# Second attention layer of a three-layer network: scores of a head pair on two 64-row halves of TensorE, and causal zeros set by GpSimd after the exponential

## What was changed

- The two heads of a pair now share a query tile, head 2k in rows 0 to 63 and head 2k+1 in rows 64 to 127, so `b_QT` has half the size. Its copies from PSUM are one on ScalarE (first half of the heads) and one on VectorE (second half), 128 rows each, in place of two on each engine of 64 rows.
- Every score matmul, for the maxima and for the exponentials, contracts over 64 rows. In the maxima, matmuls of the two heads of a pair alternate and write to different banks; their mask is now two matmuls over 64 rows of a stacked identity.
- The transposed scores have no mask. After the six items of a head pair GpSimd sets to zero what lies above the diagonal in `b_PT` ("select": two `affine_select` instructions), and `pv` waits for that in place of the exponential. The score items go by pairs, and the order of some late maxima follows.

```diff
@@ -715,6 +716,8 @@
         idf = sb("b_idf", [P, P])
         idb = sb("b_idb", [P, P], BF16)
+        idhf = sb("b_idhf", [P, 2, P])
+        idh = sb("b_idh", [P, 2, P], BF16)
         maskf = sb("b_maskf", [P, 2, P])
@@ -744,14 +747,14 @@
         r2 = sb("b_r2", [P, NC, 2, HB, DB])
         st = sb("b_st", [P, NC, 2, HB, HROW], BF16)
-        QT = sb("b_QT", [P, HB, N], BF16)
+        QT = sb("b_QT", [P, HB // 2, N], BF16)
         KT = sb("b_KT", [P, HB // 2, N], BF16)
         va = sb("b_va", [P, NC, HB, VC])
         nm = sb("b_nm", [P, 3, NC, HB])
         mb = sb("b_mb", [P, 2, NC, 2, MROW, HB // 4], BF16)
         MB = 2 * MROW * HB // 4
         mT = sb("b_mT", [MB, 2, N], BF16)
-        PT = sb("b_PT", [P, 2, HG, 1280])
+        PT = sb("b_PT", [P, 2, HG, NTI_MAX * BANK])
         oTs = sb("b_oTs", [P, NHG, N])
@@ -779,8 +782,8 @@
         MAX_ITEMS = ([(c, h, nh, 2) for c, nh in ((3, 2), (2, 2), (1, 4), (0, 8)) for h in range(0, HB // 2, nh)]
                      + [(3, h, 2, 2) for h in range(HB // 2, HB, 2)] + [(2, h, 2, 2) for h in range(HB // 2, HB - 4, 2)]
-                     + [(2, h, 1, 1) for h in range(HB - 4, HB)] + [(1, h, 2, 1) for h in range(HB // 2, HB, 2)]
-                     + [(0, h, 4, 1) for h in range(HB // 2, HB, 4)])
+                     + [(2, h, 1, 1) for h in range(HB - 4, HB)] + [(1, h, 2, 1) for h in (8, 9, 12, 13)]
+                     + [(0, h, 4, 1) for h in (8, 9)])
         NMAX = len(MAX_ITEMS)
@@ -789,6 +792,7 @@
         T_ITEMS = (((0, 0, 512),), ((1, 0, 384), (3, 384, 128)), ((2, 0, 256),))
         NTI = len(T_ITEMS)
+        NPAIR = 2 * NTI
         PT_AT = (0, 512, 1024)
@@ -832,6 +836,8 @@
             for n_ in range(HB * NTI):
                 attn("scores", i, n_)
+                if n_ % NPAIR == NPAIR - 1:
+                    attn("select", i, n_ // NPAIR)
                 if n_ < NMAX - MAX_LATE:
@@ -890,8 +896,13 @@
             sp.dma_start(X[:, 0], x1[0].rearrange("(c p) d -> p c d", p=P)).then_inc(s_x, 16)
             for dst, src in ((wb, w_qkv), (wp, w_proj), (wa, attn_w), (wn, next_w), (cosb, rope_cos), (sinb, rope_sin),
-                             (idf, ident), (maskf, causal)):
+                             (idf, ident)):
                 sp.dma_start(dst[:], src).then_inc(s_const, 16)
+            for a in range(2):
+                for r in range(2):
+                    to, of = slice(HROW * a, HROW * (a + 1)), slice(HROW * r, HROW * (r + 1))
+                    sp.dma_start(idhf[to, r, :], ident[of, :]).then_inc(s_const, 16)
+                    sp.dma_start(maskf[to, r, :], causal[of, 0, :]).then_inc(s_const, 16)
             for dst, src in ((bp, b_proj), (nb, next_b)):
@@ -913,7 +924,7 @@
                 for a in range(2):
                     row, of = HROW * a + SROW, a * (MB // 2)
-                    sp.dma_start(QT[row:row + MROW, 8 * half_ + a:8 * half_ + 8:2, :],
+                    sp.dma_start(QT[row:row + MROW, 4 * half_:4 * half_ + 4, :],
                                  mT[of:of + MB // 2, half_, :]).then_inc(s_mq, 16)
@@ -961,25 +972,27 @@
             return 2 + n_ % 2 if n_ < OVERLAP else 2 + n_ % 4
 
-        def q_rows(half_, a):
-            return (QT[HROW * a:HROW * (a + 1), 8 * half_ + a:8 * half_ + 8:2, :].rearrange("p h (c k) -> p h c k", c=NC))
-
-        def tps_rows(half_, a):
-            return tps(Q_BANKS[half_])[HROW * a:HROW * (a + 1)].rearrange("p (h c) k -> p h c k", c=NC)
+        def q_rows(half_):
+            return QT[:, 4 * half_:4 * half_ + 4, :].rearrange("p h (c k) -> p (h c) k", c=NC)
+
+        def score_item(n_):
+            hp, k, a = n_ // NPAIR, n_ % NPAIR // 2, n_ % 2
+            return 2 * hp + a, k
 
         @block.vector
         def _(dve):
             dve.wait_ge(s_const, CONSTS)
             nc.vector.tensor_copy(idb[:], idf[:]).then_inc(s_set, 1)
             nc.vector.tensor_copy(maskb[:], maskf[:]).then_inc(s_set, 1)
+            nc.vector.tensor_copy(idh[:], idhf[:]).then_inc(s_set, 1)
             nc.vector.memset(half[:], -0.5).then_inc(s_set, 1)
             dve.wait_ge(s_cT, 1)
             nc.vector.tensor_copy(cols[:], ps[:, 0, 0:NVEC]).then_inc(s_cols, 1)
 
             def fill():
-                for zero in (va, st, QT):
+                for zero in (va, st):
                     nc.vector.memset(zero[:], 0.0).then_inc(s_fill, 1)
-                dve.wait_ge(s_fill, 3)
+                dve.wait_ge(s_fill, 2)
 
@@ -1079,9 +1092,8 @@
                     nc.vector.tensor_copy(KT[:, 4 * half_:4 * half_ + 4, :].rearrange("p h (c k) -> p (h c) k", c=NC),
                                           tps(K_BANKS[half_])).then_inc(s_kTc, 1)
-                for half_ in range(2):
-                    dve.wait_ge(s_qT, i * 2 + (half_ + 1))
-                    nc.vector.tensor_copy(q_rows(half_, 1), tps_rows(half_, 1)).then_inc(s_qTo, 1)
+                dve.wait_ge(s_qT, i * 2 + 2)
+                nc.vector.tensor_copy(q_rows(1), tps(Q_BANKS[1])).then_inc(s_qTo, 1)
 
@@ -1089,8 +1101,9 @@
                 dve.wait_ge(s_S, i * NMAX + (m + 1))
                 S = ps[:, b0:b0 + banks, 0:nh // banks * w].rearrange("p b (h w) -> p b h w", w=w)
-                nc.vector.tensor_reduce(nm[:, 0, c, h:h + nh].rearrange("p (b h) -> p b h", b=banks), S,
-                                        AX.X, ALU.max, negate=True).then_inc(s_Sc, 1)
+                to = (nm[:, 0, c, h:h + nh].rearrange("p (h b) -> p b h", b=2) if banks == 2
+                      else nm[:, 0, c, h:h + 2 * nh - 1:2].unsqueeze(1))
+                nc.vector.tensor_reduce(to, S, AX.X, ALU.max, negate=True).then_inc(s_Sc, 1)
 
@@ -1185,6 +1198,16 @@
                     pool.nop(nofuse=True)
                     nc.gpsimd.tensor_tensor(X[:, i], X[:, i], bp[:].unsqueeze(1).broadcast_to([P, NC, D]), ALU.add).then_inc(s_xb, 1)
+                elif part == "select":
+                    G, k0 = m // 2, m % 2 * 2
+                    blocks = PT[:, G % 2, k0:k0 + 2, :].rearrange("p h (b x) -> p h b x", x=BANK)
+                    first, last = blocks[:, :, :, 0:P], blocks[:, :, 1, BANK - P:BANK]
+                    pool.wait_ge(s_Tc, i * (HB * NTI) + (m + 1) * NPAIR)
+                    pool.nop(nofuse=True)
+                    nc.gpsimd.affine_select(first, first, pattern=[[0, 2], [0, NTI], [1, P]], compare_op=ALU.is_ge, fill=0.0,
+                                            base=0, channel_multiplier=-1)
+                    nc.gpsimd.affine_select(last, last, pattern=[[0, 2], [1, P]], compare_op=ALU.is_ge, fill=0.0,
+                                            base=0, channel_multiplier=-1).then_inc(s_sel, 1)
 
@@ -1249,17 +1272,15 @@
 
             def keep_transposed(i):
-                for half_ in range(2):
-                    act.wait_ge(s_qT, i * 2 + (half_ + 1))
-
-                    nc.scalar.activation(q_rows(half_, 0), tps_rows(half_, 0), ACT.Copy).then_inc(s_qTe, 1)
+                act.wait_ge(s_qT, i * 2 + 1)
+                nc.scalar.activation(q_rows(0), tps(Q_BANKS[0]), ACT.Copy).then_inc(s_qTe, 1)
 
             def shift(i, half_):
                 act.wait_ge(s_mT, i * 2 + (half_ + 1))
                 nc.scalar.activation(mT[:, half_, :], mps, ACT.Copy).then_inc(s_mTc, 1)
 
             def probabilities(i, n_):
-                h, k = n_ // NTI, n_ % NTI
+                h, k = score_item(n_)
                 w = sum(x[2] for x in T_ITEMS[k])
@@ -1299,11 +1320,14 @@
             pe.wait_ge(s_const, CONSTS)
             nc.tensor.transpose(ps[:, 0, 0:NVEC], vecs[:], idf[0:NVEC, 0:NVEC]).then_inc(s_cT, 1)
-            pe.wait_ge(s_set, 3)
+            pe.wait_ge(s_set, 4)
             pe.wait_ge(s_cols, 1)
 
             def cols_of(c):
                 return slice(c * P, (c + 1) * P)
+
+            def head_rows(h):
+                return slice(HROW * (h % 2), HROW * (h % 2 + 1))
 
@@ -1382,22 +1406,23 @@
                 if m == 0:
                     pe.wait_ge(s_kTc, i * 2 + 2)
-                if m < 2:
-
-                    pe.wait_ge(s_qTe, i * 2 + (m + 1))
-                    pe.wait_ge(s_qTo, i * 2 + (m + 1))
+                    pe.wait_ge(s_qTe, i + 1)
+                if m == 1:
+                    pe.wait_ge(s_qTo, i + 1)
                 if 2 <= m < MAX_LATE or m >= MAX_LATE + 2:
                     pe.wait_ge(s_Sc, i * NMAX + (m - 1))
                 elif m == MAX_LATE:
                     pe.wait_ge(s_Sc, i * NMAX + m)
-                for b in range(banks):
-                    each = [(h0 + b * (nh // banks) + k, k * w) for k in range(nh // banks)]
-                    for h, at in each:
-                        nc.tensor.matmul(ps[:, b0 + b, at:at + w], QT[:, h, cols_of(c)], KT[:, h // 2, 0:w],
-                                         start=(at == 0), stop=False, skip_group_check=True)
-                    for h, at in each:
-                        last = nc.tensor.matmul(ps[:, b0 + b, at + c * P:at + w], idb[:], maskb[:, 0, :],
```

(31 more changed lines are left out.)

## The computation

```python
def _L0_attn_b_ref(x, w_qkv, w_proj, b_proj):
    qkv = (x @ w_qkv).reshape(B, S, 3, heads, head_dim)      # 16 heads of 8
    Q, K, V = (qkv[:, :, 0], qkv[:, :, 1], qkv[:, :, 2])
    Q = apply_rope(Q)
    K = apply_rope(K)
    attn = jnp.einsum('bqhd,bkhd->bhqk', Q, K) * scale
    attn = jnp.where(causal, attn, NEG_INF)
    attn = jax.nn.softmax(attn, axis=-1)
    out = jnp.einsum('bhqk,bkhd->bqhd', attn, V).reshape(B, S, dim)
    return out @ w_proj + b_proj

x = x + _L0_attn_a_ref(_layernorm(x), ...)
x = x + _L0_ffn_ref(_layernorm(x), ...)
x = x + _L0_attn_b_ref(_layernorm(x), ...)
x = x + _L0_ffn_ref(_layernorm(x), ...)
```

## The kernel as it stood

| | |
|---|---|
| time, median of 3 (range) | 3007.27 us (3004.65 to 3007.33) |
| span of the profiled execution | 3001.2 us |
| TensorE matmul busy | 2662.8 us (89%), 29889 instructions |
| VectorE busy | 2272.2 us (76%) |
| ScalarE busy | 1675.6 us (56%) |
| GpSimd busy | 1130.2 us (38%) |
| one turn of layer B with the MLPs, from the trace | 76.4 us |

### Profiler output for the unedited kernel

The page is one execution under the profiler, slowest core; times in us unless marked ns, Lnnn a source line. Parts: engine busy times, 40 slices in busy tenths (PEclk is TensorE's granted clock), DMA queues, the critical chain, the costliest instruction groups (busy, mean ns, idle before and its releaser), DMA issues. The chain is left out here.

```text
span 3001.2 us, 73907 instructions
## 1 busy us (share of the span) xinstructions
PE 2662.8 (89%) x29889; PEld 1741.8 (58%) x29889; DVE 2272.2 (76%) x3983; ACT 1675.6 (56%) x2307; POOL 1130.2 (38%) x794
## 2 busy tenths in 40 slices
PE   5999999999999999999999579999999999999977
PEld 3666666666666666666666345555555555555543
DVE  5888888888888888888888467666677766666653
ACT  3555555555555555555555145555555555555554
POOL 5555555555555555555555111111111111111110
PEclk9999999999999999999999789999999999999988
DMA  1000000000000000000000300000000000000000
GB/s 51 7 7 5 7 7 7 7 7 7 7 7 7 7 7 7 7 5 7 7 7 5 90 9 20 18 18 18 18 15 18 18 18 18 18 18 18 19 5 8
DMA packets 54196, 41.99 MB, mean 14 GB/s; under 512 B 2987, under 2 KB 47574, under 8 KB 53846
## 3 DMA queue, kind: packets, MB, share of 16 engines
q1 hardware_dynamic: 53974, 38.48, 4.4%
HBM read 29.29 MB, written 8.39 MB: 13 GB/s over the span
## 5 line engine op out<-in xcount | busy, mean ns | idle before, releaser
L312 DVE TENSOR_TENSOR a_mem<-a_ps,a_mem 64x520 f32<-64x520 f32 x512 | 356.0, 695 | 124.6 <-PE a_ps L584 119.3
L1092 DVE TENSOR_REDUCE b_nm<-b_ps 128x2 f32<-128x1024 f32 (+6 forms) x432 | 394.6, 944 | 52.7 <-PE b_ps L1399 48.0
L379 POOL TENSOR_TENSOR a_rc<-a_rc,a_rn 128x1024 f32<-128x1024 f32 x128 | 301.1, 2373 | 247.5 <-DVE a_rn L254 247.4
L1265 ACT ACTIVATE b_PT<-b_ps 128x512 f32<-128x512 f32 (+1 forms) x768 | 351.7, 530 | 69.8 <-PE b_ps L1443 68.2
L534 PE MATMUL a_ps<-a_wqkv,a_xnT 128*128 128x512 f32 x768 | 349.3, 604 | 29.4 <-DVE a_on L133 28.7
L549 PE MATMUL a_ps<-a_mem,a_sT 128*32 128x130 f32 x8192 | 254.3, 277 | 69.4 <-issue 39.0
L584 PE MATMUL a_ps<-a_ubd,a_sk 128*64 128x260 f32 x2048 | 268.4, 391 | 35.1 <-issue 31.7
L549 PEld LDWEIGHTS a_ps<-a_mem,a_sT 128*32 128x32 f32 x8192 | 225.2, 111 | 92.8 <-issue 92.6
L1396 PE MATMUL b_ps<-b_KT,b_QT 128*128 128x512 bf16 (+3 forms) x1024 | 231.2, 306 | 36.2 <-DVE b_nm L1092 19.3
L1440 PE MATMUL b_ps<-b_QT,b_KT 128*128 128x512 bf16 (+3 forms) x1024 | 242.8, 307 | 20.3 <-DVE b_nm L1092 13.3
L534 PEld LDWEIGHTS a_ps<-a_wqkv,a_xnT 128*128 128x128 f32 x768 | 141.2, 191 | 201.8 <-issue 137.4
(11 more groups left out here) (167 smaller groups left out, 5729.7 us busy)
## 6 DMA issues: line engine op xcount, KB each, us to landing
b_w<-in_L_ffn_w_dram SPq DMA_DIRECT2D x64, 256.0 KB, 2.9
a_xin<-in_L_attn_a_x_dram SPq DMA_DIRECT2D x64, 64.0 KB
x_dram<-a_xout SPq DMA_DIRECT2D x64, 64.0 KB
out_dram<-b_x SPq DMA_DIRECT2D x16, 256.0 KB, 2.3
a_wqkv<-in_L_attn_a_w_qkv_dram SPq DMA_DIRECT2D x1, 1536.0 KB, 7.3
b_QT<-b_mT SPq DMA_DIRECT2D x64, 12.0 KB
a_cos<-in_rope_cos_a_dram SPq DMA_DIRECT2D x1, 512.0 KB, 8.1
a_sin<-in_rope_sin_a_dram SPq DMA_DIRECT2D x1, 512.0 KB, 8.3
```

The costliest lines, as they stand in the source:

```text
L312: last = nc.vector.tensor_tensor(m, ps[rows, b0:b0 + 2, 0:BG * MC].rearrange("p h (b m) -> p h b m", m=MC), m, ALU.add)
L379: nc.gpsimd.tensor_tensor(rc[:, i, :], rc[:, i, :], rn[:, i, :], ALU.add).then_inc((s_qr, s_kr)[i], 1)
L1092: nc.vector.tensor_reduce(nm[:, 0, c, h:h + nh].rearrange("p (b h) -> p b h", b=banks), S, AX.X, ALU.max, negate=True).then_inc(s_Sc, 1)
L1265: nc.scalar.activation(PT[:, h // HG % 2, h % HG, PT_AT[k]:PT_AT[k] + w], ps[:, head_bank(n_), 0:w], ACT.Exp, scale=float(DB) ** -0.5).the ...
```

## Measured

Change in run time: +4.4%.

The changed kernel takes 3139.18 us (3132.05 to 3143.43) against 3006.53 us: 1.0441 times as long, interval 1.0421 to 1.046. Layer A's code is as before; the first of the products named next starts 8.5 us later. A turn of layer B, from the first to the last of the 16 products of `b_cos` and divided by 15, went from 76.6 us (2890.2 less 1741.5) to 84.7 us (3021.1 less 1750.0).

What follows compares the result with a forecast made beforehand. It took VectorE, then ScalarE, to limit once TensorE is relieved, with GpSimd's in-order selects delaying the last group: 3.6 - 1.2 - 0.8 = 1.6 us a turn, about 25 us over 16 turns, so 3032 us, within 2980 to 3090.

Steps and rivals of the forecast that it cites:

- the direction: Whole kernel: slower by 0.8%, 3032 us; chances slower 0.58, faster 0.31, same 0.11.
- the place: Layer B, GpSimd's queue: sixth select behind norm and MLP step 0, ending near 2262.5, when third group's values may begin.
- the small terms: Layer B: two selects about 1.25 us; one VectorE query copy less, 1.2 us; maxima gain 0.8 us a turn.
- Two selects of a pair: GpSimd, 1024 elements a pair: about 1.25 us for two instructions, estimated from a 1.04 us copy of 1024.
- One copy of the queries less: VectorE, first stretch of a layer B turn: one of two query copies goes, saving 1.2 us.
- The maxima: First stretch of a layer B turn: 0.8 us counted of at most 2.2 us gain before VectorE limits.
- the delay of 3.6 us: Layer B, last group's outputs: start near 2268.1, not 2264.51, 3.6 us later, eating the second stretch's gain.
- The strongest case against: Layer B: half-length selects and overlapping paired matmuls leave only ScalarE limiting, saving about 2 us a turn, 2975 us; faster 0.31.

## Review

### Why the prediction was wrong

**The cause.** The kernel is slower, by 4.4% (3139.18 against 3006.53 us), because TensorE's output matmuls wait for GpSimd's selects, and because the clock is lower around these waits than it was. With the selects and the wait for them taken away, and all else of the change left in, the kernel (which then leaves the causal zeros out) took 2977.58 us, 0.8% faster than before. With only the selects put into the old kernel in place of its masks, it took 3073.27 us, 2.3% slower. The trace of the changed kernel has 31 stops of TensorE for a select, two in every turn but one, of 4.07 and 1.70 us in the turn shown, 82.4 us in all.

Neither half of the change gives the 133 us by itself. With nearly the same stops (82.4 and 81.0 us) the selects cost 162 us beside 64-row matmuls, and 67 us, net of what the dropped masks gave back, beside 128-row ones. The clock shows in the output matmuls, which are the same in all these kernels: beside 64-row matmuls they are busy 50 us longer with the selects than without (234.9 against 184.8 us); in the old kernel with only the selects they are busy 15 us longer than before (186.1 against 171.0). That the waits lose the time is shown by the runs that take them away or move them; why the lower clock adds more to them beside 64-row matmuls is not shown.

**Right: the direction, and the place.** The prediction said that GpSimd has room but takes its work in order, so that the select of the sixth head pair stands behind the next sequence's norm and an MLP step, that the outputs of the third group of four heads wait for it, and that the last group waits for a select of about 1.3 us. In the trace the MLP step ends at 2322.4, the sixth select follows at once, and the outputs start at 2323.71, as it ends. Moving the norm's last addition and the MLP step behind the sixth select, and nothing else, gave 3051.07 us in one execution: 88 us back.

**Right: the small terms.** Two selects of a pair were estimated at 1.25 us from a copy of the same number of elements; they take 0.87 and 0.41. One copy of the queries less was put at 1.2 us a turn; the part of the turn ahead of the first maximum went from 17.71 to 16.43 us. The maxima were to give 0.8 us and gave 0.5.

**Wrong: the size, and the steps are the delay of 3.6 us and the clock.** The forecast added 3.6 us a turn, for a late start of the last group's outputs, to those two gains and came to 1.6 us a turn, 25 us in all. The measured change is 133 us, and the turn read from the trace is 8.9 us longer. The sum took every matmul at its old duration, with the clock at 1.00 throughout, and that failed in three places:

- The last group's outputs were to start 3.6 us late. From the last maximum they start 26.34 us on, not 19.33, so 7.0 us late. About half of the 3.4 us that were missing lie ahead of the third group's outputs, which start 19.1 us from the last maximum (the forecast had about 17.3); there the first group's eight output matmuls already took 1.93 us in place of 1.06. The rest lies behind: the eight behind the stop of 4.07 us take 1.94 us in place of 1.07.
- The late maxima, the ten that are done among the first transposed scores, were given no cost. They took 8.45 us in place of 6.45.
- The last group's own outputs were given none either. The 32 matmuls take 4.05 us in place of 2.36.

These 3.4, 2.0 and 1.7 us are nearly all of the 7.3 us a turn by which the sum was short. Comparing the changed kernel with the same kernel less its selects, 75 us of the 162 us between them are idle time before the outputs, 50 us longer output matmuls and 12 us longer score matmuls. Another 12 us are TensorE's waits for VectorE, which is slower while a select runs (the last section has the rows); the prediction had no such term. A stop was priced at its length, and here it cost about twice that.

The length of a stop does not decide the clock behind it. The last group was slow in 12 of 16 turns of the changed kernel, behind 1.70 us; in none of 16 with only the selects and 128-row matmuls, behind the same 1.70 us; and in six of 16 with GpSimd's two pieces of work moved, behind 2.64 us.

**Left out: the clock in the late maxima.** Its mean there is 0.50 to 0.56 in all 16 turns of the changed kernel. This is not new: before, it was 0.78 to 0.82 in six turns and 1.00 in ten, and the turn that the prediction was worked out from is one of the ten. With 64-row score matmuls it comes in nearly every turn and lasts longer; the selects do not bring it, since it is there in all turns without them. By itself it does not make the kernel slower than before, as the kernel without selects has it (8.04 us for the late maxima, against 6.45 before) and still wins 0.8%. That TensorE had too little to do there was the explanation at first, and it fell: with 128-row matmuls added between the maxima the clock went down in 15 of 16 turns, and the kernel took 3195.03 us. The Trainium skill, "TensorE: Matmul & The Clock Gate", section "Part 1: The HAM clock gate", ties the level to how busy the engine has been lately. The trace agrees for the first stop of a turn in the changed kernel: behind it the eight output matmuls took 1.93 or 1.94 us in 13 of 15 turns. For the 64-row stretches it does not, as the profile counts busy: with 128-row masks added to 64-row scores, and no select, TensorE was busy for 53.00 of 53.00 us at 0.50, and the kernel took 3372.29 us. What brings the lower level there stays open.

**The other side.** The strongest case against was 2975 us, with selects of half the length. It came at 2977.58 us, but only with no select at all, and with ScalarE as the limit as that sentence had it: busy 12.85 of 13.20 us between the first outputs and the last. As far as the selects go, that the two numbers agree is luck: none of half the length was run.

### What to carry to other kernels

Before work goes to an engine with room, read what stands ahead of it in that engine's own order at the moment that somebody waits for it: here 1.3 us of selects became a stop of 4 us, and moving two unrelated steps behind one select gave 88 us back. Price a stop of TensorE with the clock that may follow it, from a row of the same matmuls at both levels. Read that clock by stretch and in all turns of a loop: one turn of the kernel before showed 1.00, and six of its 16 did not. And a matmul on half the rows that pairs well (two in 0.39 us) may still lose its gain to the granted clock.

### What the runs showed of the hardware

- TensorE can have the lower clock with no gap in its work: 53.00 us busy of 53.00 at 0.50, in the kernel with 64-row scores and 128-row masks between them. 64-row score matmuls also ran at the higher level: in the changed kernel the maxima ahead of the late ones had 1.00 over 22.00 us.
- GpSimd's `affine_select` on f32 took 870 ns for 128x768 and 413 ns for 128x256: by estimate from these two, 0.9 ns for each further element of a partition.
- VectorE slowed while selects ran. Its groups `b_z`, 128x128 with f32, in the changed kernel and in the one without selects:

```profile
L1027 DVE TENSOR_SCALAR b_z<-b_x,b_fmv,b_ft 128x128 f32 (+1 forms) x128 | 54.0, 485 | 61.8 <-POOL b_ft L1185 61.8
```

```profile
L1027 DVE TENSOR_SCALAR b_z<-b_x,b_fmv,b_ft 128x128 f32 (+1 forms) x128 | 35.7, 342 | 47.1 <-POOL b_ft L1185 47.1
```

The mean is 485 ns with selects in the kernel and 342 ns without; the longest took 904 ns, against 348. The Trainium skill, "GPSIMD Engine Reference", section "1. Specifications", says that GpSimd shares its SBUF interfaces with VectorE; the trace agrees. TensorE needs these rows only in the next part of the turn. But a subtraction on the way to the rows that carry the maxima (`b_mb`) runs beside a select as well, and for `b_mb` TensorE waits. The subtraction in one turn, and TensorE's waits in the whole run, each in the changed kernel and then without selects:

```profile
2304.82 0.79 DVE L1116 TENSOR_TENSOR b_nm<-b_nm,b_mb 128x32 f32<-128x32 f32 x1
```

```profile
2313.55 0.19 DVE L1116 TENSOR_TENSOR b_nm<-b_nm,b_mb 128x32 f32<-128x32 f32 x1
```

```profile
PE b_ps L1434 <- DVE b_mb L1122: 14.8, 17, 0.9
```

```profile
PE b_ps L1424 <- DVE b_mb L1122: 3.0, 17, 0.4
```

These 12 us are a small part of the 162 us that the selects cost.
